# A depthwise 3x3 convolution fused into matmuls is taken apart: taps on VectorE, the 1x1 product on TensorE

### Which function is being tuned?

```python
def _L1_conv_ref(inp, Wv, bv, Wdw, bdw, Wom, bom, Wo):      # inp = gn(x1)
    x = inp.transpose(0, 2, 3, 1)
    value = (x @ Wv + bv).reshape(B, H, W, G, GC)           # G = 4, GC = 8
    dw = jax.lax.conv_general_dilated(inp, Wdw, (1, 1), padding=[(1, 1), (1, 1)],
                                      feature_group_count=C) + bdw[None, :, None, None]
    om = dw.transpose(0, 2, 3, 1) @ Wom + bom
    om = om[..., :G * K * K * 3].reshape(B, H, W, G, K * K * 3)
    off = om[..., :K * K * 2].reshape(B, H, W, G, K * K, 2)
    mask = om[..., K * K * 2:]
    ...                                                     # nine taps, bilinear samples of value
    out = out.reshape(B, H, W, C) @ Wo
    return out.transpose(0, 3, 1, 2)
```

### What does the change do?

Normalised rows are now kept for a whole image (with the neighbours of each tile row), each 48-pixel half strip cut in three parts of 16 pixels, whose 32 channels each lie on 32 partitions. For each half strip (a slot, 48 in all) VectorE computes the depthwise convolution in nine operations, one for each tap, the first with the bias. TensorE then multiplies one pixel of each of the three parts by block diagonal weights: one matmul of 324 columns for om and one of 96 for the values. ScalarE does all evictions (two banks of om, 648 elements, in one operation, and two of values) and normalises the next image in 24 pieces of 8 pixel rows, three operations each, one piece after every second round of evictions. VectorE keeps the reductions. Rows of x1 are loaded two pieces ahead, still three times. The store's form is kept. The core of the diff:

```diff
-    ROWS = NTY // 2
-    STEPS = B * TH
-    PAIR = 2 * TH
-    GROUP, NGRP = 3, TW // 3
-    HGRP = NGRP // 2
+    XQ, XW = K2, BLK // K2
+    OMN = 3 * G * TAPS
+    SLOTS = 2 * TH
+    PAIR = 2 * SLOTS
+    PAIRS = XW // 2
+    PIECE, NPIECE = 8, H // 8
+    PER_SLOT = NPIECE // SLOTS
+    RAW = PIECE * W + 4
+    RING = 3
...
-        raw = room.sb("raw", [KC, ROWS, W])
-
-        xn = [room.sb(f"xn{j}", [KC + 1, NTY, NTX, TW + 2]) for j in range(2)]
-        omst = [room.sb(f"omst{h}", [P, 3 * G * TAPS, BLK]) for h in range(2)]
+        ident, counts, tap = room.sb("ident", [P, P]), room.sb("count", [B, NTT]), room.sb("tap", [B, 2 * G * TAPS])
+        wom3, wdw3, bdw3 = room.sb("wom3", [KC + 1, OMW]), room.sb("wdw3", [KC, K2 * K2]), room.sb("bdw3", [KC, 1])
+        w_om, w_v = room.sb("w_om", [KC + 1, XQ, OMN]), room.sb("w_v", [KC + 1, XQ, C])
+        norm, nb = room.sb("norm", [KC, B, 2]), room.sb("nb", [KC, 2, 2])
+        zero1 = room.sb("zero1", [KC, 1])
+        raw = room.sb("raw", [KC, 2, RAW])
+
+        xn = [room.sb(f"xn{j}", [KC + 1, TH, NTY + 2, NTX * 2, XW + 2]) for j in range(2)]
+        dw = [room.sb(f"dw{h}", [KC + 1, P, XW]) for h in range(2)]
...
+        def tiles(j, row, h):
+
+            plane = xn[j][:, row % TH, 1 + row // TH:1 + row // TH + NTY]
+            return plane.rearrange("p y (t e) x -> p (y t) e x", e=2)[:, :, h]
...
+            def load(b, s):
+
+                hold(sp, normed, XQ * (NPIECE * b + s) + XQ)
+                for r in range(XQ):
+                    y0 = PIECE * TH * (s // TH) + s % TH
+                    src = x1_d[bass.ds(b, 1), :, y0:y0 + (PIECE - 1) * TH + 1:TH].rearrange("a c y x -> (a c) y x")
+                    dst = raw[r * C:(r + 1) * C, s % 2, 1:1 + PIECE * W].rearrange("p (y x) -> p y x", x=W)
+                    sp.dma_start(dst, src).then_inc(raw_in[s % 2], 16)
+
+            def store(m, b, i, h):
+
+                hold(sp, copied, FREE_BANK + 3 * PAIRS * (m + 1))
...
+                    b = pair * 2 + q // SLOTS
+                    for j in range(PER_SLOT):
+                        ahead = PER_SLOT * q + j + 2
+                        im = 1 + ahead // NPIECE
+                        unless_last(sp, pair, im > 1, lambda: load(nc.s_assert_within(pair * 2 + im, 0, B - 1), ahead % NPIECE))
...
+            for s in range(XQ):
                 for comp in range(3):
-                    nc.vector.tensor_scalar(om_cols(wall[0:KC, K2 - 1 - s], comp), om_view(wom3, comp), wdw3[:, s:s + 1], None,
-                                            ALU.mult).then_inc(w_ready, 1)
-            dve.wait_ge(wbias, 1)
-            for comp in range(3):
-                nc.vector.tensor_copy(om_cols(wall[KC:KC + 1, 1], comp), om_view(ps[KC:KC + 1, 7, 0:OMW], comp)).then_inc(w_ready, 1)
-
-            def normalize(n, b, q, e, tx):
-
-                dve.wait_ge(raw_in, 48 * (2 * n + e + 1))
-                b = nc.s_assert_within(b, 0, B - 1) if q else b
-                scale, shift = (norm[:, bass.ds(b, 1), j:j + 1].rearrange("p a n -> p (a n)") for j in range(2))
-                nc.vector.tensor_scalar(xn[q % 2][0:KC, e * ROWS:(e + 1) * ROWS, tx, 1 - tx:TW + 2 - tx],
-                                        raw[:, :, tx * (TW - 1):tx * (TW - 1) + TW + 1],
-                                        scale, shift, ALU.mult, ALU.add).then_inc(raw_free, 1)
-
-            def edges(n, q):
-
-                dve.wait_ge(raw_free, 4 * n + 4)
-                for e, ty in ((0, 0), (1, NTY - 1)):
-                    edge = const(k, "edge", KC)[:, e * TH + q % TH:e * TH + q % TH + 1]
-                    nc.vector.tensor_scalar(xn[q % 2][0:KC, ty], xn[q % 2][0:KC, ty], edge, None, ALU.mult).then_inc(xn_ready, 1)
+                    nc.vector.tensor_copy(om_cols(w_om[s * C:(s + 1) * C, s], comp),
+                                          om_view(wom3[s * C:(s + 1) * C], comp)).then_inc(w_ready, 1)
+                    nc.vector.tensor_copy(om_cols(w_om[KC:KC + 1, s], comp), om_view(wom3[KC:KC + 1], comp)).then_inc(w_ready, 1)
+
+            def taps(m, j, i, h, group):
+
+                for t in group:
+                    src, dst = tiles(j, i + t // K2 - 1, h)[0:KC, :, t % K2:t % K2 + XW], dw[h][0:KC]
+                    if t == 0:
+                        dve.wait_ge(om_ps, PAIRS * m + (FREE_PS - PAIRS))
+                        nc.vector.tensor_scalar(dst, src, wdw3[:, t:t + 1], bdw3[:], ALU.mult, ALU.add).then_inc(dw_step, 1)
+                    else:
+                        dve.wait_ge(dw_step, DW * m + t)
+                        nc.vector.scalar_tensor_tensor(dst, src, wdw3[:, t:t + 1], dst, ALU.mult, ALU.add).then_inc(dw_step, 1)
+
+            def reduce(m, i, h):
+
+                hold(dve, copied, FREE_BANK + 3 * PAIRS * (m + 1))
+                for which, op in ((0, ALU.min), (1, ALU.max)):
+                    nc.vector.tensor_reduce(ends[:, which, :, 2 * i + h], omst[h][:, 0:2 * G * TAPS], axis=AX.X,
+                                            op=op).then_inc(reduced, 1)
+                if i == TH - 1 and h == 1:
+                    dve.wait_ge(reduced, FREE_OM + 2 * (m + 1))
+                    for which, op in ((0, ALU.min), (1, ALU.max)):
+                        nc.vector.tensor_reduce(end[:, which], ends[:, which], axis=AX.X, op=op).then_inc(end_ready, 1)
...
-                        m = n * 2 + h + 1
-                        dve.wait_ge(stored[h], NST * (n + 1))
-                        for u in range(h * HGRP + 1, (h + 1) * HGRP, 2):
-                            dve.wait_ge(om_ps, n * NGRP + u + 1)
-                            for dst, src in pieces(h, u):
-                                nc.vector.tensor_copy(dst, src).then_inc(dve_copied, 1)
-                            if u in at and last:
-                                with dve.If(B // 2 - pair > 1):
-                                    steps[at[u]]()
-                                with dve.Else():
-                                    dve.sem_inc(spare, 1)
-                            elif u in at:
-                                steps[at[u]]()
-                            if u == HGRP - 3 and q == TH:
-                                image_ends(pair * 2)
-                            if u == HGRP - 3 and q == 0:
-                                with dve.If(pair > 0):
-                                    image_ends(nc.s_assert_within(pair * 2 - 1, 0, B - 1))
-                                with dve.Else():
-                                    dve.sem_inc(spare, 1)
-                        dve.wait_ge(dve_copied, m * HGRP)
-                        dve.wait_ge(act_copied, m * HGRP)
-                        for which, op in ((0, ALU.min), (1, ALU.max)):
-                            nc.vector.tensor_reduce(ends[:, which, :, 2 * i + h], omst[h][:, 0:2 * G * TAPS], axis=AX.X,
-                                                    op=op).then_inc(reduced, 1)
-                    if i == TH - 1:
-                        dve.wait_ge(reduced, 4 + 4 * TH * (b + 1))
-                        for which, op in ((0, ALU.min), (1, ALU.max)):
-                            nc.vector.tensor_reduce(end[:, which], ends[:, which], axis=AX.X, op=op).then_inc(end_ready, 1)
+                    m, j, i, h = pair * PAIR + q, q // SLOTS, q % SLOTS // 2, q % 2
+                    if q % SLOTS == 0:
+                        dve.wait_ge(normed, FREE_RAW + XQ * NPIECE * (pair * 2 + j + 1))
+                        dve.wait_ge(padded, 2 * (pair * 2 + j + 1))
+                    taps(m, j, i, h, range(0, 5))
+                    old = (q - 2) % SLOTS
+                    before = (lambda: nc.s_assert_within(pair - 1, 0, B // 2 - 2) * PAIR + PAIR + q - 2) if q < 2 else (lambda: m - 2)
+                    unless_first(dve, pair, q < 2, lambda: reduce(before(), old // 2, old % 2))
+                    taps(m, j, i, h, range(5, DW))
+                    if q == 11:
+                        image_ends(pair * 2)
+                    if q == 5:
+                        unless_first(dve, pair, True, lambda: image_ends(nc.s_assert_within(pair * 2 - 1, 0, B - 1)))
+            for h in range(2):
+                reduce(B * SLOTS - 2 + h, TH - 1, h)
...
-            act.wait_ge(cleared, 7)
-            with act.Fori(0, STEPS) as n:
-                for h in range(2):
-                    m = n * 2 + h + 1
-                    act.wait_ge(stored[h], NST * (n + 1))
-                    act.wait_ge(reduced, 2 * m)
-                    for u in range(h * HGRP, (h + 1) * HGRP, 2):
-                        act.wait_ge(om_ps, n * NGRP + u + 1)
-                        for dst, src in pieces(h, u):
-                            nc.scalar.activation(dst, src, ACT.Identity).then_inc(act_copied, 1)
+            act.sem_inc(normed, FREE_RAW)
+            act.sem_inc(copied, FREE_BANK)
+            act.wait_ge(cleared, 5)
+            act.wait_ge(weights_in, 16 * NW)
+
+            def normalize(b, j, s):
+
+                if s == 0:
```

(175 more changed lines are left out.)

78 lines of the change are left out of this document (19 added, 59 removed).

### What does the profiler show before the change?

One profiled execution on the slowest core, in us unless ns is written; L12 is line 12 of the kernel. 1 busy time (PEld: TensorE's weight loads), 2 busy tenths in 40 slices (PEclk: granted clock), 3 DMA queues, 4 the chain that ended last, 5 costly groups with the idle time before them and its releaser, 6 DMA issues. The chain is left out here.

```text
span 16916.1 us, 320559 instructions
## 1 busy us (share of the span) xinstructions
PE 13072.2 (77%) x74292; PEld 10078.2 (60%) x74293; DVE 12369.5 (73%) x7651; ACT 5769.3 (34%) x8699; POOL 8010.1 (47%) x2507
## 2 busy tenths in 40 slices
PE   5888699999967777777777777777777777777764
PEld 3444378777746656665665666665566566656553
DVE  5555223222238998998998999889899899989983
ACT  1222011111114444444444444444444444444430
POOL 0000000000026776677677677667667666776750
PEclk9888656555559999999999999999999999999997
DMA  3333344333320000100001000001000001100019
GB/s 104 116 122 122 82 100 107 96 94 99 88 69 28 27 30 29 41 29 29 27 27 45 27 28 29 29 32 38 29 28 27 30 27 37 34 29 28 27 32 260
DMA packets 744723, 964.03 MB, mean 57 GB/s; under 512 B 227333, under 2 KB 670981, under 8 KB 735878
## 3 DMA queue, kind: packets, MB, share of 16 engines
q1 hardware_dynamic: 640134, 797.02, 17.0%
q10 hardware_dynamic: 104448, 165.18, 3.2%
HBM read 544.17 MB, written 417.91 MB: 57 GB/s over the span
## 5 line engine op out<-in xcount | busy, mean ns | idle before, releaser
L1253 POOL TENSOR_TENSOR c_part<-c_hx,c_hy x1536 | 5142.9, 3354 | 2719.6 <-DVE c_vol L1288 2719.6
L1365 PE MATMUL c_acc<-c_ident,c_prod_a 128*128 128x128 f32 x26442 | 3669.9, 294 | 2579.6 <-DVE c_prod_a L1307 2569.2
L1365 PEld LDWEIGHTS c_acc<-c_ident,c_prod_a 128*128 128x128 f32 x26442 | 3156.0, 151 | 3345.1 <-DVE c_prod_a L1307 3330.2
L1307 DVE TENSOR_TENSOR c_prod_a<-c_coef,c_patch 128x1920 f32 (+3 forms) x2052 | 3835.1, 1869 | 547.5 <-PE c_acc L1365 273.8
L1288 DVE TENSOR_TENSOR c_vol<-c_vol,c_part x1536 | 3438.2, 2238 | 613.2 <-issue 417.8
L1307 DVE TENSOR_TENSOR c_prod_b<-c_coef,c_patch 128x1920 f32 (+3 forms) x2052 | 3447.0, 1680 | 2.7 <-PE c_acc L1365 2.7
L1064 ACT ACTIVATE c_coef<-c_vol x2052 | 1259.3, 614 | 6066.3 <-DVE c_prod_b L1307 5622.1
L1365 PE MATMUL c_acc<-c_ident,c_prod_b 128*128 128x128 f32 x23616 | 3201.3, 288 | 150.9 <-DVE c_prod_b L1307 109.5
L1365 PEld LDWEIGHTS c_acc<-c_ident,c_prod_b 128*128 128x128 f32 x23616 | 2807.7, 149 | 394.9 <-DVE c_prod_b L1307 366.1
L896 PE MATMUL b_ps<-b_wall,b_xn 97*128 97x108 f32 (+3 forms) x7680 | 2891.4, 571 | 57.7 <-DVE b_xn L688 35.4
L896 PEld LDWEIGHTS b_ps<-b_wall,b_xn 97*128 97x128 f32 x7680 | 2243.8, 339 | 705.1 <-issue 474.0
(11 more groups left out here) (186 smaller groups left out, 5636.6 us busy)
## 6 DMA issues: line engine op xcount, KB each, us to landing
c_patch<-v_d SPq DMA_DIRECT2D x432, 424.0 KB, 3.9
om_d<-b_omst SPq DMA_DIRECT2D x144, 864.0 KB, 5.6
c_om<-om_d ACTq DMA_DIRECT2D x192, 648.0 KB, 4.2
b_raw<-x_d SPq DMA_DIRECT2D x128, 768.0 KB, 10.4
v_d<-a_zero SPq DMA_DIRECT2D x36, 2448.0 KB, 20.7
v_d<-a_zero SPq DMA_DIRECT2D x32, 1296.0 KB, 21.0
a_xh<-in_x SPq DMA_DIRECT2D x64, 576.0 KB
x_d<-a_tmp SPq DMA_DIRECT2D x64, 576.0 KB, 7.4
```

Of the source, the lines that this page charges most:

```text
L1253: nc.gpsimd.tensor_tensor(dst, *hats_of(src, wy, wx), ALU.mult).then_inc(part_ready, 1)
L1307: nc.vector.tensor_tensor(out[:, 0:n * CCOL].rearrange("p (s x c) -> p s x c", s=n, c=GC), cf.rearrange("p (s x) -> p s x", x=BLK).unsquee ...
L1365: last = nc.tensor.matmul(acc[:, at + j * P:at + (j + 1) * P], prod[:, s * CCOL + j * P:s * CCOL + (j + 1) * P], ident[:], is_transpose=Tr ...
```

### How long did it take before?

| what | value |
|---|---|
| time, median of 3 runs | 16935.15 us (16894.95 to 16989.55) |
| the profiled execution's own time | 16917.88 us |
| its span | 16916.1 us |
| busy, whole span: TensorE / VectorE / ScalarE / GpSimd | 13072.2 / 12369.5 / 5769.3 / 8010.1 us |
| matmuls of stage b, busy | 2891.4 us |
| from 2500 to 3500 us, busy: TensorE / VectorE / ScalarE | 992.26 / 305.28 / 108.92 us |
| the same stretch: granted TensorE clock, DMA share, rate | 0.63, 0.40, 101 GB/s |
| loads of stage b's rows (768 KB per issue): issue to landing, median | 10.4 us |

### What happened to the run time?

Change in run time: -7.8%.

The changed kernel takes 15621.65 us against 16929.47 us, 1308 us less (medians of four executions each). One of the changed kernel's four executions took 29226.23 us, far from the other three (15604.2 to 15632.75); it is left out of the ratio, and why it took so long is not known. With the median of those three, 15610.56 us, the ratio is 0.9221, with a 95% interval of 0.9186 to 0.9255. The forecast was 15700 us.

What follows compares the result with a forecast made beforehand. VectorE was to bound the offset stage: 48 x 28 = 1345 us, plus 120 first-image loading, 190 image starts and 25 tail, together 1680 for 2915 us, saving 1235. Forecast 15700 us, between 15530 and 15920.

Steps and rivals of the forecast that it cites:

- the margin that was forecast: In the offset stage, per half strip: VectorE allowed 28 us, TensorE about 22 us, so VectorE sets the pace.
- The tail: End of the offset stage, not hidden behind VectorE's half strips: adds 25 us to the forecast stretch.
- The way to the other side: Offset stage: loads, two pieces ahead, queue behind stores, every normalisation waits; kernel 17080 us; slower by over 0.5%: 0.04.
- The stage of 3070 us: Offset stage if loads queue behind stores: four pieces landing at 10.4 us each, slot over 60 us, 48 x 64.

### Why was the prediction right, and where it was off?

The forecast was 15700 us, the kernel took 15621.65 (16929.47 before). The main cause of the gain is that TensorE, rid of the depthwise taps, has 420 result columns for three pixels in place of 1164: with the 1164 put back alone, 1042 of the 1360 us return that the stage had gained. All that the change touches is the stage that makes offsets and values; "the stretch" is the time from its first tap (before the change: its first matmul) to its last matmul, 2915 us before and 1555 us after.

**What bounded the old kernel.** It was said that TensorE sets the pace of the offset stage, with 1164 result columns for three pixels. True: with the columns put back alone in the changed kernel (each matmul issued two or three times), the stretch of 1555 us became 2597 us. The other 318 us stayed away because TensorE did the same columns in 2344 us at a mean granted clock of 0.77, where the old kernel took 2893 us at 0.58; 230 us of that went into waits at image starts that the old kernel did not have. And with only 420 columns in the old kernel, the outer taps left out, its 2915 us became 1249. The two do not add up to one number, because what takes over from TensorE is another thing in each: VectorE in the changed kernel, the waits for loaded rows (415.0 us, with the DMA engines 87% busy) in the old one.

**What sets the pace now.** It was said that VectorE does, with nine taps and two reductions, 28 us for each of 48 half strips. Measured: 901.2 + 64.2 us of taps and 355.4 us of reductions; from the first tap's start to the last tap's end, 2041.4 to 3571.7 us, less 208 us of waits at image starts, the 48 took 1322 us, 27.5 each. With the first tap done four times, 4.0 us more for VectorE in each half strip, the stretch became 194 us longer; with three more evictions, 3.1 us more busy time for ScalarE in each, 3 us longer. The Trainium skill, "VectorE: DVE Perf Modes", section "The perf-mode tier table", puts a float32 tensor_scalar of 2048 elements in the 2x tier with 1227 ns and a tensor_tensor in the 1x tier with 2293 ns; this trace has 1337 ns for the first tap, a tensor_scalar, so it agrees on that tier. The other taps are scalar_tensor_tensor, which reads two tensors like tensor_tensor, and took 2347 ns: near the 1x time. The times here are 50 to 110 ns longer.

**TensorE's share.** 22 us for a half strip was forecast from the mean rate of the old kernel; at a granted clock of 0.50 its pairs of matmuls start every 1.51 us, and sixteen of them take 24.2 us. That is only 3 us below VectorE, about half of the margin that was forecast: the step took the old kernel's rate, at a mean granted clock of 0.58, without asking whether it would hold, and the new kernel's mean was 0.52. The profile after, in order of time (start, duration):

```profile
2577.39 1.34 PE L914 MATMUL b_ps<-b_w_om,b_dw 97*128 97x324 f32 x2
...
2578.90 1.34 PE L914 MATMUL b_ps<-b_w_om,b_dw 97*128 97x324 f32 x2
...
2580.41 1.34 PE L914 MATMUL b_ps<-b_w_om,b_dw 97*128 97x324 f32 x2
```

**What is not hidden.** Seven image starts at 27 us, 190 in all, were forecast, as VectorE waits for the last piece that ScalarE normalises; measured (300.0 - 91.7) / 7 = 29.8 us each, 208 in all. The size was near, but most of the wait is TensorE's: in the one that starts at 2589.9 us its matmuls fill 24.5 of the 29.7 us at a granted clock of 0.50, and ScalarE's last eviction and last piece take the rest. With three more evictions a half strip for ScalarE these waits grew by only 0.5 us each. That they cost what they show was seen by moving the two reductions into the wait: 52 us of wait gone, 51 us of time gone. The tail was put at 25 us and took 24, from the end of the last tap to the last matmul.

**The term that was too large** is the loading and normalising of the first image, 120 us. It took 91 us (1950.2 to 2041.4), 3.8 us a piece in place of 5, and 42 us of them lie before 1991.8 us, where the old kernel's first matmul stood, as normalisation starts 18.6 us earlier than it did and the old stage had its own loads and normalising there. Counted from 1991.8 us, the sum is 50 + 1322 + 208 + 24 = 1604 us where 1680 were forecast; these 76 us are the size of the whole error (78 us against the median, 67 against the profiled execution's own 15632.75). Within them the half strips, 22 us shorter than forecast, and the image starts, 18 us longer, nearly cancel, which is luck.

**The way to the other side** that was named, loads that queue behind the stores and hold every normalisation, did not come about: ScalarE waited 30.9 us for rows in all, all but 1.5 of it ahead of the first tap. A load of 192 KB landed after 3.7 us (median), where 10.4, measured on loads of 768 KB, had been assumed. The DMA engines, forecast at about 68%, were 59% busy. (The stage of 3070 us named for that case would have made the kernel 17090 us, not 17080.)

**ScalarE** was forecast with 23.5 us a half strip. Its normalisation of 576 elements took 865 ns, not 700, its evictions 1289 and 255 ns: 24.8 us of records in a half strip with normalisation. As they overlap, it was busy 1009 us of the stretch, 21 a half strip on average; it was hidden either way.

### What carries over to other kernels?

A small filter that is folded into a matmul costs result columns for each of its taps; if the profile shows TensorE without a gap and the others waiting for it, moving the taps to an engine with slack can pay until that engine is full; here it did, and the two ended within 3 us of each other (27.5 and 24.2 us a half strip). After such a move look for the places where the new chain cannot overlap, here the start of each image, 30 us each: work that does not depend on the awaited data can go into that wait, as the two reductions did for 51 us. And to learn what a removed cost was worth, put it back alone: that shows its share without what came with it. To take it away in the old kernel shows which limit stands next, here the loaded rows, with the DMA engines 87% busy.

### What did the runs show of the hardware?

TensorE's clock did not follow how busy it was. In the kernel before it was busy 99% of the stretch at a mean granted clock of 0.58; with only 420 columns left in that kernel it was busy 63% at 0.74. In the kernel before the clock stood at 0.50 of full speed (1.2 GHz) with TensorE busy for 20 of 20 us in window after window, rose to 1.00 (2.4 GHz) at about 2783 us, and fell again at about 2935 us (window, TensorE's busy us and records, clock, DMA share, GB/s):

```profile
2760.00:2780.00 20.00, 20.00 (x50) 0.50 0.70 120
2780.00:2800.00 20.00, 20.00 (x72) 0.91 0.42 74
2800.00:2820.00 20.00, 20.00 (x77) 1.00 0.73 217
...
2900.00:2920.00 20.00, 20.00 (x76) 1.00 0.08 27
2920.00:2940.00 20.00, 19.03 (x65) 0.85 0.28 102
2940.00:2960.00 20.00, 20.00 (x51) 0.50 0.87 187
```

At the upper level 77 matmul records pass in 20 us, at the lower 50. Neither edge stands alone in the trace. Just ahead of the rise, and at no other time in the image, TensorE does two small matmuls of another kind, which transpose an image's minima and maxima (L874). The fall comes within 2 us after a step's start, where TensorE waits 0.97 us for VectorE (start and duration, then windows as above):

```profile
2781.92 0.64 PE L874 MATMUL b_ps<-b_k,b_end 128*72 128x128 f32 x2
...
2933.58 5.01 PE L896 MATMUL b_ps<-b_wall,b_xn 97*128 97x420 f32 x11 [0.97 <-DVE b_vst L718]
```

```profile
2932.00:2934.00 2.00, 1.03 (x5) 0.99 0.00 0
2934.00:2936.00 2.00, 2.00 (x6) 0.50 0.71 252
```

So it goes in the whole stretch: all six rises follow such a pair within 4 us (a seventh pair, at 4182.9 us, brings none), and all six falls follow such a wait within 5 us (the wait at 2845 us, with the clock at 1.00, brings none). In the changed kernel all seven rises follow the pair within 4 us, and the clock falls some 8 us later, when TensorE has done its half strip and stands idle. The pair is not needed, though: with the columns put back the clock rises eight times, never behind it, and with 420 columns in the old kernel it rises dozens of times in 1249 us. What the pair has to do with the rise was not tested.

In the changed kernel with its columns put back each of the eight falls came while TensorE stood idle, seven at an image start and one at the end. At the first of them TensorE stood idle for over 20 us, and when it had work again the clock stayed low (ahead of the first fence line it had been at 1.00 for over 100 us):

```profile
2320.00:2330.00 10.00, 10.00 (x40) 1.00 0.26 52
2330.00:2340.00 10.00, 4.37 (x18) 0.87 0.27 56
2340.00:2350.00 10.00, 0.00 (x0) 0.50 1.04 333
...
2370.00:2380.00 10.00, 10.00 (x27) 0.50 0.00 0
...
2450.00:2460.00 10.00, 10.00 (x27) 0.50 0.43 116
```

The Trainium skill, "TensorE: Matmul & The Clock Gate", section "What's actually happening", says that "the default state is throttled, and activity releases the throttle". The fall after idle time agrees with it; that the clock stays at 0.50 for long stretches in which the trace shows TensorE busy without a gap does not, and there the measurement decides. Why it rose at 2783 us in the kernel before stays open. Where TensorE sets the pace the clock is worth a lot: 548 us of TensorE's time between two kernels of the same columns. Where VectorE sets it, as in the slots of the changed kernel, in which VectorE waited 4.4 us for TensorE in all, a mean of 0.52 costs next to nothing; at the image starts, where VectorE waits for TensorE's 24.5 us at 0.50, it does cost.
